# A CIN recommender tower on one core: one plain-float32 pair becomes a split pair handled by VectorE, and the order of the work is laid out anew

**Trace summary.** One profiled execution on the slowest core, in us unless ns is written; L12 is line 12 of the kernel. 1 busy time (PEld: TensorE's weight loads), 2 busy tenths in 40 slices (PEclk: granted clock), 3 DMA queues, 4 the chain that ended last, 5 costly groups with the idle time before them and its releaser, 6 DMA issues.

```text
span 2484.1 us, 32761 instructions
## 1 busy us (share of the span) xinstructions
PE 2380.2 (96%) x8912; PEld 1618.3 (65%) x8912; DVE 2265.0 (91%) x2001; ACT 1459.8 (59%) x1737; POOL 2143.8 (86%) x1382
## 2 busy tenths in 40 slices
PE   0689999999999999999999999999999999999998
PEld 0456666666766666666666666666666666666666
DVE  1689999999999999999999999989999999999996
ACT  1446566665665656665655656656665665666663
POOL 6489988989988898999889988888999889998864
PEclk9999999999999999999999999999999999999999
DMA  3757567566755757666666856747665665856750
GB/s 94 255 172 243 189 202 233 189 215 219 231 187 187 238 190 237 213 204 205 205 216 201 258 178 205 242 158 229 228 202 192 210 225 188 264 185 201 236 183 21
DMA packets 277469, 504.65 MB, mean 203 GB/s; under 512 B 24736, under 2 KB 35504, under 8 KB 277184
## 3 DMA queue, kind: packets, MB, share of 16 engines
q1 hardware_dynamic: 256960, 499.02, 60.9%
q0 software_dynamic: 20480, 5.28, 1.6%
HBM read 478.66 MB, written 25.57 MB: 203 GB/s over the span
## 4 chain that ended last, share of the span: by engine, by line
PE 88%; POOL 7%; issue 3%; DMA 1%; DVE 0%; ACT 0%; SPq 0%; POOLq 0%; ACTq 0%
PE acc L800 84%; POOL emb L453 3%; POOL loP L463 3%; PE misc L832 1%; PE misc L840 1%; PE misc L833 1%; PE misc L809 1%; PE misc L847 0%; DMA rot<-x_scratch 0%; DMA x_scratch<-x0T 0%; DVE zP L722 0%; DVE zD L726 0%; DVE loD L734 0%; DMA emb<-in_tbl,ids_sb 0%; ACT hiD L577 0%
## 5 line engine op out<-in xcount | busy, mean ns | idle before, releaser
L463 POOL TENSOR_TENSOR loP<-zP,hiP 128x1024 fp32r<-128x1024 f32 (+1 forms) x576 | 1376.2, 2400 | 151.3 <-PE acc L800 89.9
L800 PE MATMUL acc<-zF,wF 128*128 128x512 f32 (+2 forms) x1920 | 901.7, 594 | 0.0
L572 ACT ACTIVATE hiP<-zP 128x1024 fp32r<-128x1024 f32 (+1 forms) x576 | 609.5, 1058 | 348.5 <-DVE zP L722 237.5
L577 ACT ACTIVATE hiD<-zD 128x1024 fp32r<-128x1024 f32 x448 | 460.0, 1027 | 535.4 <-DVE zD L726 318.5
L453 POOL DMA_INDIRECT emb<-in_tbl,ids_sb x640 | 611.1, 955 | 161.9 <-issue 144.9
L734 DVE TENSOR_TENSOR loD<-zD,hiD 128x1024 fp32r<-128x1024 f32 x448 | 547.6, 1222 | 74.7 <-ACT hiD L577 69.3
L800 PE MATMUL acc<-hiP,wL 128*128 128x512 f32 (+1 forms) x1152 | 530.4, 460 | 18.3 <-ACT hiP L572 18.3
L800 PEld LDWEIGHTS acc<-zF,wF 128*128 128x128 f32 (+2 forms) x1920 | 361.4, 189 | 284.8 <-issue 247.4
L800 PE MATMUL acc<-hiP,wH 128*128 128x512 f32 (+1 forms) x1152 | 453.7, 394 | 0.0
L800 PE MATMUL acc<-loP,wH 128*128 128x512 f32 (+1 forms) x1152 | 407.6, 435 | 15.5 <-POOL loP L463 15.2
L800 PE MATMUL acc<-hiD,wL 128*128 128x512 f32 x896 | 403.3, 450 | 6.6 <-ACT hiD L577 6.6
(11 more groups left out here) (54 smaller groups left out, 2131.1 us busy)
## 6 DMA issues: line engine op xcount, KB each, us to landing
bcB<-x_scratch SPq DMA_DIRECT2D x192, 1024.0 KB, 5.4
bcA<-x_scratch SPq DMA_DIRECT2D x128, 1024.0 KB, 7.8
rot<-x_scratch SPq DMA_DIRECT2D x64, 1792.0 KB
x_scratch<-x0T SPq DMA_DIRECT2D x64, 390.0 KB
rep<-x_scratch SPq DMA_DIRECT2D x192, 78.0 KB
emb<-in_tbl,ids_sb POOLq DMA_INDIRECT x640
bcA<-in_w_rows SPq DMA_DIRECT2D x2, 1280.0 KB, 9.6
wt<-in_W_top SPq DMA_DIRECT2D x2, 512.0 KB, 11.5
```

The costliest lines, as they stand in the source:

```text
L463: nc.gpsimd.tensor_tensor(loP[:rows, n % RPL, :, :], zP[:rows, n % RPZ, :, :], hiP[:rows, n % RPH, :, :].bitcast(F32), ALU.subtract).then_ ...
L572: nc.scalar.activation(hiP[:rows, n % RPH, :, :], zP[:rows, n % RPZ, :, :], ACT.Copy).then_inc(s_hiP, 1)
L577: nc.scalar.activation(hiD[:rows, n % RDH, :, :], zD[:rows, :, :], ACT.Copy).then_inc(s_hiD, 1)
L800: mm = nc.tensor.matmul(acc[:, layer, :], w, x, start=begin and t == 0, stop=end and t == len(terms) - 1)
```

**Old kernel.**

| | before |
|---|---|
| time, median of three runs | 2485.95 us |
| the profiled execution: time, span | 2485.93 us, 2484.1 us |
| granted TensorE clock, mean | 0.996 |
| TensorE matmul busy | 2380.2 us (96%) |
| VectorE busy | 2265.0 us (91%) |
| GpSimd busy | 2143.8 us (86%) |
| ScalarE busy | 1459.8 us (59%) |
| chain that ended last | PE 88%, POOL 7%, issue 3%, DMA 1% |

**Computes.**

```python
e = stack([tbl_f[ids[:, f]] for f in range(39)], axis=1)         # (2048, 39, 16)
x0 = xk = e
for idx, (W, b) in enumerate([(w0, b0), (w1, b1), (w2, b2)]):    # W: (39, fk, 128), fk = 39, 64, 64
    z = relu(einsum('bhd,bkd,hks->bsd', x0, xk, W) + b[None, :, None])
    if idx < 2:
        xk = z[:, :64, :]; direct.append(z[:, 64:, :])
    else:
        direct.append(z)
z = sum(concatenate(direct, axis=1), axis=-1)                    # (2048, 256)
h = concatenate([z, dense_ctx], axis=1)
h = relu(h @ W_top1 + b_top1)                                    # 272 -> 512
h = relu(h @ W_top2 + b_top2)                                    # 512 -> 256
y = h @ W_top3                                                   # 256 -> 1
```

**Patch.** In the tables that say which pair goes which way, one plain pair of layer 2 (segment H) becomes a D pair, so a chunk has 8 D, 9 P and 6.5 plain pairs where it had 7, 9 and 7.5 (the half is a single tile). On VectorE segment H becomes D P l D P l D F l D l; segments 0 and 1 keep their counts in another order, T is as it was. TensorE's order of parts, the places of ScalarE's and GpSimd's other tasks among their pairs, and the number of gathers after each of GpSimd's subtractions are listed anew. No function is changed.

```diff
--- before.py
+++ after.py
@@ -34,37 +34,37 @@
 
 
 VECTOR = {
-    "0": "PFPF",
-    "H": "DPlDPlDFFl",
-    "1": "PDPFlFDPlDPFl",
+    "0": "PPFF",
+    "H": "DPlDPlDFlDl",
+    "1": "PDFFlPDPlDFPl",
     "T": "PDFl",
 }
 
 
 TENSOR = (
-    "0h0 top1 top2 0h1 0h3 dense 0l0 Hh0 Hh1 Hh2 Hl0 0h2 0l2 Hl2 Hh3 Hh4 Hh5 Hl1 top3 half0 Hl4 Hh6 "
-    "1h1 1h3 1h0 Hl3 1h4 1h2 1l0 1l1 1h6 1h5 half1 1l5 1l2 1h9 1h7 1l6 1l7 1h8 1l8 Th2 Th0 Tl0 Th1 "
-    "Tl1"
+    "top2 0h0 0h2 top1 0l0 Hh0 Hl0 0h1 Hh1 dense Hh3 Hh2 Hl2 0h3 0l1 Hh5 Hh4 Hl4 Hl1 Hh6 half0 top3 "
+    "Hl3 1h0 1h1 Hl6 half1 1h2 1h3 1h4 1l0 1l1 1h5 1l5 1h6 1l4 1h7 1h8 1l6 1l7 1h9 1l9 Th0 Th2 Tl0 "
+    "Th1 Tl1"
 ).split()
 
 
 SCALAR_AT = {
-    "top2": ("H", 3),
-    "top3": ("1", 4),
-    "embD": ("1", 0),
-    "top1": ("1", 5),
+    "top2": ("1", 0),
+    "rep": ("1", 7),
+    "half0": ("1", 2),
+    "maps1": ("0", 1),
+    "top1": ("1", 0),
+    "top3": ("T", 0),
+    "dense": ("1", 0),
+    "maps0": ("H", 6),
+    "half1": ("T", 2),
     "maps2": ("H", 2),
-    "maps0": ("H", 5),
-    "maps1": ("0", 1),
-    "rep": ("T", 0),
-    "half0": ("1", 2),
-    "half1": ("1", 7),
-    "dense": ("H", 2),
+    "embD": ("H", 6),
 }
 POOL_AT = {
-    "finish2": ("H", 1),
+    "finish2": ("1", 1),
     "add01": ("H", 0),
-    "add2": ("H", 1),
+    "add2": ("1", 0),
 }
 RF, RPZ, RPH, RPL, RDH, RDL = 2, 3, 3, 2, 2, 2
 COPIES = 5
@@ -75,10 +75,10 @@
 
 
 SLOTS = [
-    2, 1, 0, 2, 1, 0, 0, 0, 3,
-    2, 0, 1, 2, 4, 1, 0, 0, 2,
-    2, 0, 0, 0, 4, 0, 0, 2, 0,
-    1, 2, 1, 1, 0, 2, 0, 0, 3,
+    1, 1, 0, 4, 1, 0, 0, 0, 4,
+    1, 0, 2, 2, 2, 1, 0, 0, 3,
+    2, 0, 0, 0, 4, 0, 0, 1, 0,
+    0, 2, 0, 2, 0, 2, 0, 0, 4,
 ]
 LATE_SLOTS, EARLY_FROM = 19, 22
 EARLY = sum(SLOTS[EARLY_FROM:])
```

**Predicted.** The prediction took VectorE, at 37.78 us a chunk against TensorE's 36.92, to become the limit. It summed 2486 + 55 (VectorE's longer chunk) + 26 (layer 0's copies) = 2567, written as 2566 us, between 2535 and 2600.

**Outcome.** Run time went up by 4.2%.

The changed kernel takes 2590.52 us (median of four runs, 2587.68 to 2595.82) where the kernel before takes 2485.91: 4.2% slower, ratio 1.042 (95% interval 1.0406 to 1.0433).

The account below looks back on a forecast made before the run.

Parts of the forecast that it names:

- the other side: VectorE's waits fall into gaps it already has, TensorE still sets the pace: up to 30 us saved, about 2460; faster 0.04.
- VectorE's own cycle: VectorE's chunk grows from 35.49 to 37.78 us, above TensorE's 36.92, and becomes the limit: 55 us over 64 chunks.
- the failed step: On TensorE, six split matmuls give way to four plain ones, saving at most 0.47 us a chunk from 36.92.
- 1.13 us for the subtraction: On VectorE, one subtraction more in every chunk, 1.13 us start to start.
- 1.16 for the wait: At segment H's end l starts 2.29 us after its D instead of 1.13: VectorE waits 1.16 us a chunk.
- up to 0.4 for layer 0's copies: ScalarE copies layer 0's result only behind H's last high part, outlasting VectorE's l: 0.4 us a chunk, 26 us more.
- The prediction's chunk: VectorE's time a chunk: 35.49 + 1.13 + 1.16 = 37.78 us, with 0.4 more for layer 0's copies.
- the prediction named this without a number: On VectorE each D also waits for the l before it, "a little more again"; no size given.

**Why the prediction was right, and which steps were off.**

The prediction was slower, 2566 us, between 2535 and 2600; measured were 2590.52 us, slower. The direction and the mechanism held; the size was 24 us short, and the price of the other side was wrong.

**The main cause: VectorE's own cycle became longer than TensorE's.** The prediction said that segment H now ends with a product and the subtraction that needs ScalarE's copy of it, that VectorE stands still there, and that this lifts its chunk (one of the 64 steps of the kernel) above TensorE's 36.92 us. After the change the four chunks of a block take 38.2, 38.4, 38.4 and 38.6 us, where they took 38.0, 35.5, 38.7 and 35.5. TensorE, busy for all of a block of four chunks before (147.67 us), now stands 5.1 of 153.6 us, and VectorE waited for TensorE only 1.8 us in all from 200 to 2400 us. Kept in the same order and with only operations of that pair shortened, the undisturbed chunk moved as a chain of four steps would: with the product, the copy and the subtraction done for 64 of 512 columns it fell from 38.2 to 36.6 us (2537.65 us in all), with the copy alone short to 37.4 (2569.68), and with the subtraction alone short it stayed at 38.2 (2589.90). The chain is the D product, ScalarE's copy of it, layer 0's copies, and the first product of the next segment: 3.75 us from the first to the last in the trace. (38.40 - 36.92) x 63 chunks = 93 us, the larger part of the 105. Not all of it would go with the pair: with that pair alone put back to plain only 38 us went, as the failed step below explains.

**The sum of that chain was nearly right, its split was not.** The prediction added 1.13 us for the subtraction, 1.16 for the wait and up to 0.4 for layer 0's copies; with the product's own 1.13 that makes 3.82 us from product to product, against 3.75 measured. (The 1.33 us that it took for layer 0's copies is the length of both together, and its 0.4 is worked out so.) The trace shows an idle time of 1.09 us ahead of the subtraction and 0.21 to 0.53 ahead of the next product. But the subtraction is not a price of its own: cut from 1.23 to 0.29 us it gave back nothing, because VectorE only waited longer for layer 0's copies. What is paid is ScalarE's work in a row, the copy of the product and layer 0's copies, and the subtraction hides beside the second.

**What was too small.** The prediction's chunk was 37.78 + 0.4 = 38.18 us; the mean measured is 38.40, and 0.22 x 63 = 14 us. The product that follows a subtraction on the one zD buffer starts 1.26 us after it (1285.38 to 1286.64) instead of 1.13; the prediction named this without a number, and the change adds one more such place: 0.13 us a chunk, about 8 of the 14. The Trainium skill, in Perfetto Trace Analysis under Per-engine timelines, says that for VectorE and ScalarE the reported end is when the write is acknowledged, and that the semaphore follows it: on this reading what depends on an operation begins behind its recorded end. The trace agrees: recorded lengths are 1.22 to 1.23 us, an independent operation starts before that end (1.13 us after the one ahead of it) and a dependent one after it (1.26).

The rest is at GpSimd's gathers, the fetches of the next block's embeddings. In the changed kernel three of them stood 6.3 to 7.3 us, against one such stand of 6.6 us before (its timeline, the gathers that came late):
```profile
347.86 0.95 POOL L453 DMA_INDIRECT emb<-in_tbl,ids_sb  x1 [7.33 <-issue]
...
1702.68 0.95 POOL L453 DMA_INDIRECT emb<-in_tbl,ids_sb  x1 [6.86 <-issue]
...
2150.01 0.95 POOL L453 DMA_INDIRECT emb<-in_tbl,ids_sb  x1 [6.27 <-issue]
```
The chunks around them took 46.5, 45.0, and 41.8 and 42.3 us, some 22 us over their neighbours; around the one of before it was 4.5. So 17 us come from there, and 14 + 17 is about the 30 us by which the profiled execution (2595.82) lies above the forecast. The stands come with the new layout: each of the eight kernels made from the changed one has three at about the same places of the run (5 to 7.2 us, but for one of 3.3), while the pair put alone into the old layout has one, of 6.4. Which of the moves does it, and why gathers stand, is not shown.

**The step that failed: TensorE's pace.** The prediction priced the other side as TensorE's old pace less up to 0.47 us a chunk, about 2460 us, and so took the new order on TensorE for as good as the old. It is not. With the pair plain again and all else new the kernel took 2552.13 us, 66 more than before. In that kernel TensorE, busy throughout a block before, stood 3.0 us of one, about 47 us in all (an estimate, 16 x 3.0), and the late gathers add to it. Its trace shows for what: from 200 to 2400 us the matmuls waited 40.5 us and the weight loads, which go ahead of them, 76.0 us for GpSimd's low parts, where they had waited 5.4 and 16.2. With two parts of layer 0 put ahead of the first low part, as the old order has them, the kernel with the plain pair took 2521.81 us, 30 less, and TensorE stood 1.6 us a block. So behind VectorE's cycle stood a second limit, which the slower cycle hides: 37.88 us a chunk with the plain pair, under VectorE's 38.40. That this step did not spoil the forecast is luck: the prediction gave no reason why the new order should be as good. The same move in the changed kernel gained nothing and cost 37 us (2627.85): TensorE then waited for ScalarE's high parts instead, was busy through a first and a third chunk of 39.07 and 40.91 us, longer than VectorE's 38.4, and stood in the other two; its mean granted clock fell from 0.989 to 0.977. How much each of these cost is not shown. With the pair short on VectorE and ScalarE and the move made, it was 2519.63 us.

**What stays open.** The last 35 us or so above the kernel before, with the pair short or plain and that place mended. With the pair plain, 1.6 us of standing TensorE a block is about 26 us of them (16 x 1.6, an estimate), in the second and fourth chunk. The third, in which TensorE does the first top layer, is the longest (40.7 us where it was 38.7), but TensorE is busy through all of it, with 158 matmul records where there were 150: work has moved into it. Which of the moved tasks is to blame wasn't tried. With the pair short, a part of the first limit is left: the second chunk takes 36.75 us, the 38.43 of the changed kernel less the 1.67 taken out of the chain, where VectorE needed 35.5 before. That TensorE's saving would come out as time in a better order isn't shown either: no run here is faster than the kernel before. With the pair put alone into the old order, its low part at one place there, the kernel took 2836.73 us; whether another place would do better wasn't tried.

**What to carry to other kernels.**

When a conversion takes work from the limiting engine and gives it to one with a few per cent of slack, add up that other engine's whole cycle, waits for other engines included, and not its busy share: it stayed at 91% here while the limit moved. An operation that stands right behind the one whose result another engine must answer first costs the round trip: the subtraction started 2.32 us after its product here, where independent operations start 1.13 us apart. A second task behind that answer (here layer 0's copies) can hide the operation's own time entirely. To tell the cause from the order, shorten operations in place: experiments that moved work between places made new waits and answered little, those that left the order alone moved the undisturbed chunk by what the chain says.

**What was not expected of the hardware.**

TensorE's clock falls even in this dense kernel. In the changed kernel TensorE stood for 1.74 us for a low part (its weight loads for 2.57), and its next matmuls started 0.43 us apart instead of 0.23. Busy time and granted clock (PEclk) of the changed kernel around it, and the matmuls:
```profile
core 0: us, PE busy (x) PEld busy (x) DVE busy (x) ACT busy (x) POOL busy (x), PEclk, DMA share, GB/s
1199.00:1201.30 2.30, 0.57 (x2) 0.00 (x0) 2.07 (x2) 2.30 (x3) 2.26 (x1) 1.00 0.48 134
1201.30:1205.00 3.70, 3.69 (x9) 2.93 (x10) 3.62 (x4) 2.42 (x3) 3.41 (x3) 0.54 0.85 281
1205.00:1209.00 4.00, 4.00 (x19) 3.23 (x19) 3.93 (x5) 1.03 (x1) 3.34 (x2) 1.00 0.92 274
```
```profile
1201.31 1.07 PE L800 MATMUL acc<-loP,wH 117*128 117x512 f32 x2 [1.74 <-POOL loP L463]
1202.17 0.63 PE L800 MATMUL acc<-hiD,wL 128*128 128x512 f32 x1
1202.60 0.63 PE L800 MATMUL acc<-hiD,wH 128*128 128x512 f32 x1
```
In that stretch the granted clock is 0.54, close to the lower of its two levels (1.2 of 2.4 GHz), and it is full again in the next. So this short wait of TensorE cost its own length and eight slow matmuls behind it, some 1.6 us (8 x 0.20, an estimate). Over whole runs the mean granted clock was 0.996 before, 0.989 in the changed kernel, and 0.977 with the two parts of layer 0 put ahead in it. The Trainium skill, in TensorE: Matmul & The Clock Gate, Part 1, says that the throttled state is the default and that activity releases it; the rise in these rows agrees with that.
